# A two-layer token model: step sizes and input products of the state scan spread to its lanes by repeated DMA reads instead of PE matmuls, with other banks and shorter chains beside it

## The chip, the cores and the metric

One core of one Trainium2 chip. The metric is the device time of one execution in microseconds.

## What is computed

The input is 8 rows of 512 token ids. In the reference a row passes through five layers, each added to the running `h` (64 columns, fp32):

```python
h = tok(x)                      # gather of three tables, three gelu branches, fuse, layer norm
h = h + attn(layernorm(h))      # 4 heads of 16, softmax over 512 keys
h = h + moe(layernorm(h))       # shared expert and 8 experts of 256, top 2 of 8 weighted
h = h + mamba_block(layernorm(h))
h = h + moe2(layernorm(h))      # 8 experts of 128, top 2 of 8, softmax of the two logits
```

The state scan in `mamba_block` is the part that the change is named for. There are 128 channels d and 16 states n, 2048 lanes per row, and the scan runs over 512 steps:

```python
dt  = softplus(dt @ dt_proj_w.T + dt_proj_b)             # (512, 128)
dA  = exp(dt[..., None] * A)                             # (512, 128, 16)
dBu = dt[..., None] * Bs[:, :, None, :] * xi[..., None]
h   = a * h + bu ;  y = einsum('bdn,bn->bd', h, c)       # for each step
```

## The kernel before

Each row is taken through five stages: T (tokens), A (attention), B (first experts), C (scan), D (rest of the block, second experts). A sixth stream, E, holds the decays `dA` of C. Every engine runs its instructions in one fixed order, written out as strings (`ORDER`): each letter is one piece of that stage, and `turns` takes the next piece of the letter's stream. So the rows overlap as the strings say, and an engine whose next piece must wait does nothing else meanwhile. Buffers and PSUM banks are guarded by semaphores; PSUM is cut into T (1 bank), A (2), B (2), C (2) and D (1).

Stage C of one row, in the order of its steps:

- `ln3`, `inproj`, `conv`, `xproj`, `dtproj`, `softplus` give dt and, as `dd[:, 1]`, dt times the input (L891), both 128 channels x 512 steps in fp32.
- `dsplit` cuts both into three bf16 parts: ACT copies (L589, L593) and DVE subtractions (L897, L901). SP writes the parts to `d_scr` in DRAM (L344) and reads them back into `T` (L347), 96 rows with four channels' steps behind one another in each.
- 16 groups of 128 lanes (8 channels x 16 states). PE spreads dt to the lanes with a selecting matrix, `decay` (L1231, into C bank 0); ACT makes `dA` by an exponential (L600). PE spreads the input product likewise, `grp` (L1239, into C bank 1); DVE multiplies it with `Br` (L907) in place and scans (L913) into `hst`; POOL multiplies with `Cr` into `hc` (L445). The PE matmul of group k waits for the scan of group k-1, since they share a bank.
- `ysum` (L1248) adds the 16 states on PE, `yout` closes the stage.

Beside it stand the steps that the change also touches. `s2` (L1103) makes scores in one bank, and ACT takes exponentials (L527). `split` makes bf16 parts of q and k; SP writes them to `qk_scr` (L331) and reads them into QS and KS (L337, L340); for KS the source is repeated 3 times, 2 times and once. `router` picks two experts and makes weights, with a power on POOL (L423) and short DVE steps (L785 to L843). Each expert is up matmul, gelu, down matmul, weighted eviction in one set of banks (`up0`/`down0` L1195, L534, L1202, L858; `up1`/`down1` L1279, L618, L1286, L954). `gelus()` and `exps()` load ACT's function table when the function changes (L467).

## Time and profile before

| | us |
|---|---|
| median of 3 runs | 1121.38 (1117.88 to 1126.17) |
| the profiled execution | 1116.65 |
| its span, first to last instruction | 1114.0 |
| mean granted TensorE clock | 0.865 of 2.4 GHz |

PE is TensorE's matmul, PEld its weight load, DVE VectorE, ACT ScalarE, POOL GpSimd, SP SyncE; a q behind an engine's name is its queue, which issues DMAs. Times in the rows are us from the start of the span. Each engine's busy time leaves out waits, semaphores and the issue of DMAs. L907 is line 907 of the kernel before.

### The profile page before, as it was taken

The numbers are of one execution on the slowest core, as the hardware profiler recorded it, in microseconds if no ns is written. First come the engines' busy times: TensorE is split into PE (matmuls) and PEld (weight loads), VectorE is DVE, ScalarE is ACT, GpSimd is POOL, SyncE is SP. The second block draws the span as 40 slices with busy tenths as digits, with TensorE's granted clock in tenths as the row PEclk, the third lists the DMA queues.
The fourth block names the chain that finished last, engine by engine and source line by source line (L and its number), as shares of the span: only waits on it lengthen the run. The fifth ranks groups of instructions, "written<-read, shape, count | busy, mean of one in ns | idle before, by whom it ended". The sixth has DMA issues, their size and how long they took to land.

```text
span 1114.0 us, 14023 instructions
## 1 busy us (share of the span) xinstructions
PE 866.8 (78%) x5152; PEld 391.0 (35%) x5152; DVE 664.5 (60%) x1501; ACT 616.4 (55%) x938; POOL 380.2 (34%) x393
## 2 busy tenths in 40 slices
PE   4477687688889898888979888898797877577555
PEld 1233334342534344343434443344233422211221
DVE  3151532677476787786678767876774585466221
ACT  2114266575366857664788567865867472464111
POOL 6201311235413561363245323622451363144111
PEclk9978889698889999989999989998999887666555
DMA  4200200400201020120110101011000100100000
GB/s 141 49 5 12 55 1 1 110 1 1 54 6 52 1 59 29 29 43 12 34 29 1 49 26 32 7 43 58 1 1 5 58 1 5 56 1 0 5 0 5
DMA packets 19740, 30.07 MB, mean 27 GB/s; under 512 B 6104, under 2 KB 15832, under 8 KB 19544
## 3 DMA queue, kind: packets, MB, share of 16 engines
q1 hardware_dynamic: 18136, 26.69, 8.3%
q0 software_dynamic: 1536, 2.49, 1.7%
q8 instruction: 40, 0.66, 0.3%
q14 instruction: 28, 0.23, 0.1%
HBM read 18.69 MB, written 10.49 MB: 26 GB/s over the span
## 4 chain that ended last, share of the span: by engine, by line
PE 49%; ACT 19%; DVE 18%; issue 5%; DMA 5%; POOL 3%; SPq 1%; POOLq 0%; DVEq 0%; ACTq 0%
PE pB L1195 5%; PE pD L1279 5%; ACT L467 5%; PE pB L1202 4%; DVE hst L913 4%; DMA KS<-qk_scr 3%; PE pD L1286 3%; PE pC L1248 2%; ACT P L527 2%; ACT dA L600 2%; PE pA L1103 2%; PE pC L1239 2%; PE pA L1111 2%; ACT hid L534 2%; PE pA L1084 2%
## 5 line engine op out<-in xcount | busy, mean ns | idle before, releaser
L445 POOL TENSOR_TENSOR hc<-hst,Cr 128x512 f32<-128x512 f32 x128 | 163.7, 1279 | 154.4 <-DVE hst L913 154.4
L913 DVE TENSOR_TENSOR_SCAN hst<-dA,pC 128x512 f32<-128x512 f32 x128 | 155.9, 1218 | 4.6 <-ACT dA L600 1.8
L467 ACT ACT_TABLE_LOAD x113 | 145.0, 1283 | 2.7 <-PEq L1385 0.7
L534 ACT ACTIVATE hid<-pB,wts 128x512 f32<-128x512 f32 x144 | 90.9, 683 | 76.6 <-PE pB L1195 76.5
L403 POOL TENSOR_TENSOR ln_rs<-ln_ve,neg_half 128x4 f32<-128x4 f32 x56 | 59.2, 1057 | 213.5 <-DVE ln_ve L672 182.7
L907 DVE TENSOR_TENSOR pC<-pC,Br 128x512 f32<-128x512 f32 x128 | 89.0, 696 | 52.4 <-PE pC L1239 51.8
L740 DVE TENSOR_REDUCE nmax<-pA 128x1 f32<-128x512 f32 x128 | 84.5, 683 | 46.6 <-PE pA L1084 46.4
L437 POOL TENSOR_TENSOR acc<-acc,ye 128x256 f32<-128x256 f32 x56 | 43.0, 767 | 189.6 <-DVE ye L858 189.3
L600 ACT ACTIVATE dA<-pC,a_neg 128x512 f32<-128x512 f32 x128 | 87.9, 687 | 33.6 <-PE pC L1231 24.0
L618 ACT ACTIVATE hidb<-pD,wts 128x512 f32<-128x512 f32 x64 | 44.0, 687 | 112.0 <-PE pD L1279 111.6
L527 ACT ACTIVATE P<-pA 128x512 f32<-128x512 f32 x128 | 76.3, 596 | 43.4 <-PE pA L1103 42.9
L1202 PE MATMUL pB<-hid,wts 128*64 128x256 f32 x576 | 84.4, 417 | 18.3 <-ACT hid L534 18.2
L1195 PE MATMUL pB<-x,wts 64*128 64x256 f32 x576 | 89.9, 435 | 6.5 <-DVE ye L858 5.4
L1279 PE MATMUL pD<-xz,wts 128*128 128x512 f32 x128 | 85.1, 752 | 8.1 <-DVE yeb L954 6.9
L1103 PE MATMUL pA<-QS,KS 128*128 128x512 bf16 x128 | 53.7, 419 | 22.6 <-ACT P L527 20.0
L1231 PE MATMUL pC<-T,sel_dn 128*128 128x512 bf16 x128 | 52.9, 413 | 21.8 <-ACT dA L600 21.5
L1239 PE MATMUL pC<-T,sel_dn 128*128 128x512 bf16 x128 | 54.2, 423 | 20.0 <-DVE hst L913 19.5
L1195 PEld LDWEIGHTS pB<-x,wts 64*128 64x128 f32 x576 | 54.4, 204 | 40.0 <-DVE ye L858 16.5
L1084 PE MATMUL pA<-KS,QS 96*128 96x512 bf16 x128 | 49.9, 434 | 22.8 <-DMA KS<-qk_scr 15.9
L954 DVE SCALAR_TENSOR_TENSOR yeb<-pD,wts,mbc 128x256 f32<-128x256 f32 x64 | 30.6, 477 | 54.7 <-PE pD L1286 54.6
L1286 PE MATMUL pD<-hidb,wts 128*64 128x256 f32 x256 | 49.5, 471 | 17.0 <-ACT hidb L618 15.2
L858 DVE SCALAR_TENSOR_TENSOR ye<-pB,wts,mbc 128x256 f32<-128x256 f32 x64 | 30.7, 480 | 52.7 <-PE pB L1202 52.4
(246 smaller groups left out, 1419.3 us busy)
## 6 DMA issues: line engine op xcount, KB each, us to landing
d_scr<-hc SPq DMA_DIRECT2D x8, 768.0 KB, 3.7
T<-d_scr SPq DMA_DIRECT2D x8, 768.0 KB, 5.2
wts<-in_weights SPq DMA_DIRECT2D x1, 3184.0 KB, 10.3
qk_scr<-P SPq DMA_DIRECT2D x16, 192.0 KB, 2.8
QS<-qk_scr SPq DMA_DIRECT2D x8, 192.0 KB
KS<-qk_scr SPq DMA_DIRECT2D x8, 192.0 KB
QS<-qk_scr SPq DMA_DIRECT2D x8, 128.0 KB
KS<-qk_scr SPq DMA_DIRECT2D x8, 128.0 KB
```

The costliest lines, as they stand in the source:

```text
L445: g.tensor_tensor(hc[:, k, :], hst[:, k % 2, :], Cr[:, :], ALU.mult).then_inc(sem["hc_ready"], 1)
L467: nc.scalar.preload_act_table_set(name)
L527: act(P[:, k % 8, :], pA[:, 0, :], ACT.Exp, scale=DH ** -0.5).then_inc(sem["exp_done"], 1)
L534: act(hid[:, ch, :].rearrange("p (x c) -> p x c", x=2), pB[:, :, HALF * ch:HALF * ch + HALF], ACT.Gelu, bias=w("b1_0", cols=(2 * e + ch, 2 ...
L600: act(dA[:, k % 4, :], pC[:, 0, :], ACT.Exp, scale=a_neg[:, k:k + 1]).then_inc(sem["da_ready"], 1)
L740: v.tensor_reduce(nmax[:, 2 * n + i:2 * n + i + 1], pA[:, i, :], AX.X, ALU.max, negate=True).then_inc(sem["max_done"], 1)
L907: tt(pC[:, 1, :], pC[:, 1, :], Br[:, :], ALU.mult).then_inc(sem["dbu_ready"], 1)
L913: v.tensor_tensor_scan(hst[:, k % 2, :], dA[:, k % 4, :], pC[:, 1, :], 0.0, ALU.mult, ALU.add).then_inc(sem["scanned"], 1)
L1195: last = mm(pB[:, x_, HALF * ch:HALF * ch + HALF], w("w1_0", half(x_), (at, at + 128)), x2[half(x_), :], start=True, stop=True)
L1202: last = mm(pB[half(x_), 0, 0:HALF], w("w2_0", cols=(64 * (2 * e + ch), 64 * (2 * e + ch) + 64)), hid[:, ch, HALF * x_:HALF * x_ + HALF], ...
L1279: mm(pD[:, 0, :], w("w1_1", cols=(128 * e, 128 * e + 128)), x6z[:, :, :], start=True, stop=True).then_inc(sem["hid1_done"], 1)
L1286: last = mm(pD[half(x_), 0, 0:HALF], w("w2_1", cols=(64 * e, 64 * e + 64)), hidb[:, e % 2, HALF * x_:HALF * x_ + HALF], start=True, stop=True)
```

## The change

- dt and the product are no longer split. SP writes each, in fp32, to `d_scr` (2, 128, 512), and then issues 32 reads per row: one for each of 16 groups and each of the two. Each read fills a tile of 128 lanes x 512, 256 KB; the source is 8 channels, each row repeated 16 times. Rings of 4 tiles (`RA`, `RX`) stand for `dA` and the new `dX`. ACT takes the exponential in place; the DVE product reads `dX` and writes one of the two C banks by turns, one group ahead of the scan. The lanes of a group are now 8 neighbouring channels' (`a_log`, `sel_y` follow).
- Banks by row: in row 0 scores go round three banks and the first experts round two pairs of banks; the last row has two pairs too; the second experts of the last two rows go round two banks, and the last row's masks round four; `ysum` of the last row goes to an A bank.
- Short chains: the router weights come from a tanh on ACT, (1 + t)/2 and (1 - t)/2, in place of the power on POOL, an addition, a reciprocal and a product; the three-way splits of the masks and of the maxima lose one step or two by subtracting into bf16 at once.
- All five order strings are written anew.

```diff
+RA, RX = 4, 4
...
-    d_scr = nc.dram_tensor("d_scr", (2, 3, 128, S), bf16, kind="Internal").ap()
+    d_scr = nc.dram_tensor("d_scr", (2, 128, S), fp32, kind="Internal").ap()
...
+        def score_banks(b):
+            return [A0, B0, B1] if b == 0 else [A0]
+        def expert_pairs(b):
+            return [pB, pC] if b == 0 else [pB, pA] if b == LAST else [pB]
+        def y_bank(b):
+            return A0 if b == LAST else C0
+        def moe_banks(b):
+            return [D0, T0] if b >= LAST - 1 else [D0]
+        def mask_banks(b):
+            return [A0, A1, B0, B1] if b == LAST else [D0]
...
+            def spread(i, k):
+                return (d_scr[i].rearrange("(q a j) c -> a q j c", q=4, a=4)[k // 4, k % 4].unsqueeze(1).to_broadcast([8, NS, S]))
+            def softplus(b):
+                for i, v in enumerate(("dt", "dx")):
+                    sp_.wait_ge(sem[v + "_ready"], nth(v + "_ready", b))
+                    sp_.dma_start(d_scr[i], dd[:, i, :]).then_inc(sem[v + "_out"], 16)
+                    yield
+            def decay(b, k):
+                if k == 0:
+                    sp_.wait_ge(sem["dt_out"], nth("dt_out", b))
+                if k >= RA:
+                    sp_.wait_ge(sem["scanned"], nth("scanned", b, k - RA + 1))
+                sp_.dma_start(dA[:, k % RA, :], spread(0, k)).then_inc(sem[f"dt_in{k % RA}"], 16)
+            def grp(b, k):
+                if k == 0:
+                    sp_.wait_ge(sem["dx_out"], nth("dx_out", b))
+                if k >= RX:
+                    sp_.wait_ge(sem["dbu_ready"], nth("dbu_ready", b, k - RX + 1))
+                sp_.dma_start(dX[:, k % RX, :], spread(1, k)).then_inc(sem[f"dx_in{k % RX}"], 16)
...
-            turns("SP", {"split": split, "dsplit": dsplit, "turn": store})
+            turns("SP", {"split": split, "softplus": softplus, "decay": decay, "grp": grp, "turn": store})
...
-                a.wait_ge(sem["dt_spread"], nth("dt_spread", b, k + 1))
-                if k >= 4:
-                    a.wait_ge(sem["scanned"], nth("scanned", b, k - 3))
-                act(dA[:, k % 4, :], pC[:, 0, :], ACT.Exp, scale=a_neg[:, k:k + 1]).then_inc(sem["da_ready"], 1)
+                a.wait_ge(sem[f"dt_in{k % RA}"], nth(f"dt_in{k % RA}", b, 16 * (k // RA) + 16))
+                act(dA[:, k % RA, :], dA[:, k % RA, :], ACT.Exp, scale=a_neg[:, k:k + 1]).then_inc(sem["da_ready"], 1)
...
-                tt(pC[:, 1, :], pC[:, 1, :], Br[:, :], ALU.mult).then_inc(sem["dbu_ready"], 1)
-                yield
+                if k >= 2:
+                    v.wait_ge(sem["scanned"], nth("scanned", b, k - 1))
+                v.wait_ge(sem[f"dx_in{k % RX}"], nth(f"dx_in{k % RX}", b, 16 * (k // RX) + 16))
+                tt(pC[:, k % 2, :], dX[:, k % RX, :], Br[:, :], ALU.mult).then_inc(sem["dbu_ready"], 1)
+            def grp(b, k):
+                if k == 0:
+                    dbu(b, 0)
+                    yield
+                if k + 1 < GROUPS:
+                    dbu(b, k + 1)
+                    yield
...
+            def router(n):
+                def fn(b):
+                    gelus()
+                    a.wait_ge(sem[f"r{n}"], nth(f"r{n}", b, NT + 1))
+                    act(ex2[:, n, :], dlt[:, n, :], ACT.Tanh, scale=-0.5).then_inc(sem[f"e{n}"], 1)
...
-            def decay(b, k):
-                if k == 0:
-                    pe.wait_ge(sem["dstack_in"], nth("dstack_in", b))
-                else:
-                    pe.wait_ge(sem["da_ready"], nth("da_ready", b, k))
-                mm(pC[:, 0, :], sel_dn[:, k % 4, :], T[:, 0, S * (k // 4):S * (k // 4) + S], start=True, stop=True).then_inc(sem["dt_spread"], 1)
-
-            def grp(b, k):
-                if k == 0:
-                    pe.wait_ge(sem["cr_ready"], nth("cr_ready", b))
-                    pe.wait_ge(sem["dstack_in"], nth("dstack_in", b))
-                else:
-                    pe.wait_ge(sem["scanned"], nth("scanned", b, k))
-                mm(pC[:, 1, :], sel_dn[:, k % 4, :], T[:, 1, S * (k // 4):S * (k // 4) + S], start=True, stop=True).then_inc(sem["dx_spread"], 1)
...
+                    mm(ring[k % len(ring)], KS[:, h, 128 * kt:128 * kt + 128], QS[:, h, :], start=True, stop=True).then_inc(sem["s2_done"], 1)
```

The first 100 pieces of SP's order, before (40 in all) and after (304):

```
-        "AAAAAACCAACCAADCCAADCCAADCCAADCCDCCDCCDD"
+        "AAAACCCEEECCCCECCECECECECECECECECECECEEAAAADCCCEEECCCCECCECECECECECECECECECECEEAACCCEEEECCCCCCECECEC"
```

## Rows read from the trace of the kernel before

**Rows 1.** Page, part 1: busy time, share and instructions of each engine.
```profile
PE 866.8 (78%) x5152; PEld 391.0 (35%) x5152; DVE 664.5 (60%) x1501; ACT 616.4 (55%) x938; POOL 380.2 (34%) x393
```

**Rows 2.** Stretches: us, busy PE PEld DVE ACT POOL, clock, DMA share, GB/s.
```profile
227.80:275.80 48.00, 40.53 (x254) 15.42 (x254) 38.85 (x54) 32.28 (x49) 22.96 (x20) 0.93 0.00 1
...
350.50:401.10 50.60, 43.84 (x281) 17.48 (x279) 40.80 (x57) 38.64 (x58) 29.14 (x28) 1.00 0.07 16
...
401.10:456.40 55.30, 50.26 (x351) 26.10 (x347) 40.72 (x118) 33.82 (x56) 16.91 (x18) 1.00 0.17 45
...
727.10:783.60 56.50, 46.93 (x316) 25.13 (x308) 39.65 (x128) 34.17 (x52) 13.18 (x15) 0.94 0.15 43
...
977.80:1025.40 47.60, 35.15 (x115) 9.72 (x119) 34.05 (x41) 28.34 (x35) 23.93 (x22) 0.63 0.00 1
...
1025.40:1114.00 88.60, 53.10 (x181) 19.71 (x173) 15.53 (x58) 12.67 (x23) 12.19 (x14) 0.54 0.01 3
```

**Rows 3.** Groups of instructions by line, whole span.
```profile
L913 DVE TENSOR_TENSOR_SCAN hst<-dA,pC 128x512 f32<-128x512 f32 x128 | 155.9, 1218 | 4.6 <-ACT dA L600 1.8
...
L907 DVE TENSOR_TENSOR pC<-pC,Br 128x512 f32<-128x512 f32 x128 | 89.0, 696 | 52.4 <-PE pC L1239 51.8
...
L1239 PE MATMUL pC<-T,sel_dn 128*128 128x512 bf16 x128 | 54.2, 423 | 20.0 <-DVE hst L913 19.5
```

**Rows 4.** Timeline of DVE and of SP's queue, row 4, ahead of its burst.
```profile
661.39 0.69 DVE L891 TENSOR_TENSOR hc<-hc,u 128x512 f32<-128x512 f32 x1
...
665.51 0.37 SPq L344 DMA_DIRECT2D d_scr<-hc  x1
...
669.20 0.34 SPq L347 DMA_DIRECT2D T<-d_scr  x1
...
680.18 1.22 DVE L913 TENSOR_TENSOR_SCAN hst<-dA,pC 128x512 f32<-128x512 f32 x1 [0.30 <-ACT dA L600]
```

**Rows 5.** Instructions of line 340: duration in ns, min, median, max.
```profile
L340 SPq DMA_DIRECT2D KS<-qk_scr x24: 408/682/855, 50.3 to 728.4; - x24
```

**Rows 6.** Stretches within the KS loads (3 and 2 copies) and the T load; columns as rows 2.
```profile
53.80:55.80 2.00, 1.60 (x2) 0.29 (x2) 0.00 (x0) 0.35 (x1) 0.00 (x0) 1.00 0.19 61
...
56.40:57.40 1.00, 0.00 (x0) 0.00 (x0) 0.00 (x0) 0.49 (x1) 0.00 (x0) 1.00 0.13 53
...
216.30:220.50 4.20, 4.05 (x36) 1.90 (x36) 2.20 (x4) 1.94 (x2) 0.00 (x0) 0.50 0.75 206
```

**Rows 7.** Page, part 6: DMA issues, count, KB each, us to landing.
```profile
d_scr<-hc SPq DMA_DIRECT2D x8, 768.0 KB, 3.7
...
out_h<-outs SPq DMA_DIRECT2D x16, 64.0 KB, 1.7
```

**Rows 8.** Stretches of row 0: score exponentials, experts 1 to 8; columns as rows 2.
```profile
79.50:100.70 21.20, 14.25 (x57) 4.12 (x57) 1.25 (x4) 10.03 (x17) 4.85 (x6) 0.70 0.10 15
...
135.10:179.60 44.50, 35.66 (x218) 16.66 (x218) 15.56 (x31) 30.71 (x42) 6.11 (x8) 0.88 0.00 1
```

**Rows 9.** Chain that ended last, experts of the last row: start, us, what.
```profile
1095.79 2.09 PE pD L1279 x2
...
1098.64 1.14 PE pD L1286 x4
...
1100.35 2.09 PE pD L1279 x2
```

**Rows 10.** Instructions of lines 840 and 907 on DVE: ns min, median, max.
```profile
L840 DVE TENSOR_TENSOR mk_r<-mk_r,mk x16: 169/192/1290, 120.0 to 1069.2; 128x32 f32<-128x32 f32 x16
...
L907 DVE TENSOR_TENSOR pC<-pC,Br x128: 677/699/700, 226.8 to 1023.4; 128x512 f32<-128x512 f32 x128
```

**Rows 11.** Timeline of DVE and POOL within the burst of row 4.
```profile
686.72 1.22 DVE L913 TENSOR_TENSOR_SCAN hst<-dA,pC 128x512 f32<-128x512 f32 x1
...
688.02 1.27 POOL L445 TENSOR_TENSOR hc<-hst,Cr 128x512 f32<-128x512 f32 x1 [1.98 <-DVE hst L913]
...
688.05 1.29 DVE L840 TENSOR_TENSOR mk_r<-mk_r,mk 128x32 f32<-128x32 f32 x1
```

More of the change, by code:

```diff
@@ L97, with steps_of @@
 }
+LAST = NB - 1
+def steps_of(stage, row):
+    if stage == "B" and row in (0, LAST):
+        two = [f"{step}0_{e}" for e in range(0, 8, 2) for step in ("up", "up+", "down", "down+")]
+        two = [(name.replace("+", "").split("_")[0] + f"_{int(name.split('_')[1]) + 1}") if "+" in name else name for name in two]
+        return STAGES["B"][:5] + two[:4] + ["mask0"] + two[4:] + ["up0_8", "down0_8"]
+    if stage == "D" and row >= LAST - 1:
+        return (STAGES["D"][:STAGES["D"].index("up1_0")] + ["up1_0", "up1_1", "mask1", "down1_0"]
+                + [name for e in range(2, E) for name in (f"up1_{e}", f"down1_{e - 1}")] + ["down1_7", "turn"])
+    return STAGES[stage]
 STREAMS = "TABCED"
@@ L151 @@
+        "EEDD"
     ),
@@ L300, in pieces @@
                 for row in range(NB):
-                    for step in STAGES[stage]:
+                    for step in steps_of(stage, row):
                         kind, _, n = step.partition("_")
@@ L455, in _ @@
             steps = {f"ln{j}b": rstd(j) for j in range(NLN)}
-            steps |= {"gather": gather, "router0": router(0), "router1": router(1), "down0": down0, "grp": grp, "down1": down1}
+            steps |= {"gather": gather, "down0": down0, "grp": grp, "down1": down1}
             turns("Pool", steps)
@@ L1194, in up0 @@
                         at = F0 * e + 128 * ch
-                        last = mm(pB[:, x_, HALF * ch:HALF * ch + HALF], w("w1_0", half(x_), (at, at + 128)), x2[half(x_), :], start=True, stop=True)
+                        last = mm(bank[:, x_, HALF * ch:HALF * ch + HALF], w("w1_0", half(x_), (at, at + 128)), x2[half(x_), :], start=True, stop=True)
                 last.then_inc(sem["hid0_done"], 1)
             def down0(b, e):
+                pairs = expert_pairs(b)
+                bank = pairs[e % len(pairs)]
                 pe.wait_ge(sem["gelu0"], nth("gelu0", b, 2 * e + 2))
@@ L1201, in down0 @@
                     for x_ in range(2):
-                        last = mm(pB[half(x_), 0, 0:HALF], w("w2_0", cols=(64 * (2 * e + ch), 64 * (2 * e + ch) + 64)),
-                                  hid[:, ch, HALF * x_:HALF * x_ + HALF], start=(ch == 0), stop=(ch == 1), skip_group_check=True)
+                        last = mm(bank[half(x_), 0, 0:HALF], w("w2_0", cols=(64 * (2 * e + ch), 64 * (2 * e + ch) + 64)),
+                                  hid_of(b, e)[:, ch, HALF * x_:HALF * x_ + HALF], start=(ch == 0), stop=(ch == 1), skip_group_check=True)
                 last.then_inc(sem["w2_0_done"], 1)
@@ L1247, in ysum @@
                     for s in range(4):
[L1248 removed]
+                        last = mm(y_bank(b)[32 * s:32 * s + 32, :], sel_y[:, r, :], hc[:, 4 * r + s, :], start=(r == 0), stop=(r == 3))
                 last.then_inc(sem["y_sum"], 1)
```

273 lines of the change are left out of this document (120 added, 153 removed).

## The prediction

> **What bounds the kernel now.** The page of the profile comes first: PE is busy for 866.8 of 1114.0 us, DVE for 664.5, ACT for 616.4 [rows 1]. No engine is full, so averages don't settle it. The next view is the table of stretches, cut at the first and last scan of each row. It shows that the kernel is a train of eight bursts (16 scans each, 42 to 51 us long, 47.1 us in the mean) and rests between them of 49 to 75 us [rows 2]. In the bursts and rests of rows 0 to 4 PE is busy for 81 to 92% of the time; in the last burst for 35.15 of 47.60 us, and behind it for 53.10 of 88.60 us. From the first scan of row 1 (350.5) to that of row 7 (977.8) there are six periods of 104.6 us. So in the middle PE is nearly full and the row's own chain (C) is nearly gapless; at both ends only the chain counts.
>
> Inside a burst a group costs 47.1/16 = 2.9 us. Its own DVE work is 0.70 (product L907) and 1.22 (scan L913), together 1.92 us; the rest is the round through PE (two spreading matmuls of 0.42 us, one bank for each kind) and other rows' work on DVE [rows 3]. The last thing ahead of a burst is the handing over: in row 4 the input product ends at 662.1, the pieces are written to DRAM at 665.5, read back at 669.2 and the first scan starts at 680.2 [rows 4]. From the product's end to the end of the last scan (727.1, where rows 2 begin the rest) pass 65.0 us. I take this 65 as the unit of the C chain (62 to 73 us in the eight rows).
>
> **The spread: what is removed.** Per row 32 matmuls go from PE, 13.4 us [rows 3]; with the three-way split go four ACT copies and four DVE subtractions of 512 columns; one bank wait per group goes. PE then has no part in a burst's round: product k+1 is issued ahead of scan k, in two banks by turns. DVE alone would need 16 x 1.92 = 31 us.
>
> **What is added.** 32 DMAs per row of 256 KB (128 packets of 2 KB), each issued by SP, each for one lane tile. Issue: a broadcast read of this kind holds SP for 0.68 us at the median [rows 5], so 1.4 us for a pair; this hides under the pair's own transfer. Transfer: no row shows this DMA, so it is bounded by the nearest ones. The KS loads are reads with a repeated outer dimension too, of 3 copies and of 2. While they run, 0.19 and 0.13 of the 16 engines are busy, that is 3.0 and 2.1 engines: as many as copies. They move 61 and 53 GB/s, 20.1 and 25.5 GB/s an engine [rows 6]. The read of T, with 96 rows outermost, keeps 0.75 of 16 busy at 206 GB/s, 17.2 an engine [rows 6]. The new source has an outer dimension of 8 rows, each repeated 16 times. By the pattern of the KS rows it runs on 8 engines, 16 packets on each. At 25.5, 20.1 and 17.2 GB/s a packet takes 80, 102 and 119 ns, a DMA 1.28, 1.63 and 1.91 us, and the pair of one group 2.6, 3.3 and 3.8 us. I take 2.9, between the two KS rows, since they are the same sort of read and only the number of engines lies elsewhere. The Trainium skill has this as a rule (page "DMA: Bandwidth & Descriptors", section "Why a DMA increments its semaphore by 16 and not by 1"): the number of engines is the largest up to 16 that divides the slowest dimension of both sides. It gives 8 here, and the trace agrees with it on KS (3.0 and 2.1 engines); if it did not hold, the transfer would not be the bound.
>
> So the burst is paced by the DMA queue at 2.9 us a group, not by DVE: 46.4 us instead of 47.1. The rings of four tiles are enough for that pace: from a scan's end to its slot's refill pass two issues (1.4), up to two transfers (2.9), start and landing (1.7, what a store of 64 KB takes in all [rows 7]) and the exponential (0.7), 6.7 us, against three groups of 2.9.
>
> The handing over shrinks. After dt is ready there is one write of 256 KB (between the 3.7 us of d_scr's 768 KB and the 1.7 of the store: 3.2), an issue of 0.7, start and landing 1.7, 32 DMAs of 1.45 us, and product and scan of the last group, 0.7 + 1.2: 54 us, where the chain has 65 now (69.8, 72.5, 66.8, 69.5, 65.0, 62.4, 66.9, 65.3 by row). The saving is 8 to 18 us a row, if what stands behind it can use it.
>
> **What moves.** DVE is busy for 38.9 to 46.0 us in the bursts of rows 0 to 4 [rows 2], of which 30.6 are the burst's own; 8 to 15 us are other rows' work. In the new written order of DVE the bursts hold 0.5 to 3.6 us of it in rows 1 to 6. So some 8 us per row move into the rests, where DVE was busy for about 70% of the time: 8/0.7 = 11 us each. In the waits for a transfer DVE can't take up anything else, since its order is fixed. Rows 1 to 4: saved 18.5 + 12.8 + 15.5 + 11.0 = 58, paid 4 x 11 = 44, net -14 us. Rows 5 to 7 have less to move and PE is less full: 8.4 + 12.9 + 11.3 = 33, of which I take 26. PE's 13.4 us a row are not counted again: they are the room in which this happens.
>
> SP's order: the waits of `split` (for the attention rows' pieces) now stand between the DMAs of two rows. A late `split` would hold the next spread, and a late spread the next `split`. In the order they stand after the last pair of a burst, so I cost this at nothing; uncovered, it is the 2.9 us round of qk_scr once a row.
>
> **Banks by row, short chains.** Row 0: the score exponentials come every 1.33 us in a stretch where PE is busy 14.25 of 21.20 us; three banks can give 7 us. Experts in pairs: 44.5 us with PE busy 35.66, at most 8 us [rows 8]. But the new DVE order puts the burst of row 0 ahead of nearly all expert work of row 1: between the two bursts stand 84 us of DVE work, by instruction count times duration, against 53 before. The rests of rows 1 to 4 (the first and the last in rows 2) took 237.2 us for 189 us of work counted so, 1.25 for one. Row 0 would scan from 227.8 - 15 - 11 = 202 on, and row 1 from 202 + 46 + 84 x 1.25 = 353, as now (350.5). I count 0 for the front (bounds -25 and +15). End: in the last two rows two banks serve the experts. One expert takes 4.56 us now, of which PE has 2.09 + 1.15 [rows 9]: 3.3 us with two banks, 8 x 1.25 = 10 us; the four mask banks save about 4, the shorter router (tanh on ACT for a power on POOL and three DVE steps, two casts) 2: -16 us. Table loads fall from 113 to 95, 18 x 1.28 = 23 us of ACT, which is not the bound; nothing.
>
> **Sum.** 1116.65 (the profiled execution; span 1114.0) - 14 - 26 - 16 = 1060.7. The median of the runs is 4.7 us higher, 1065.
>
> **Another cost, of a port.** The new product reads dX and Br, both in SBUF. Small DVE operations with two SBUF inputs that meet a running hc product of POOL take that product's whole time: L840 takes 0.19 us at the median and up to 1.29, and L907, with one input in PSUM, never passes 0.70 [rows 10]; the long L840 starts with the 1.27 us product on POOL and ends with it [rows 11]. The Trainium skill says the same ("SBUF — State Buffer", section "Who interferes with whom"): such a pair excludes each other for the whole instruction. Whoever starts first wins. POOL starts 0.08 us after the scan's end (686.72 + 1.22 to 688.02); a waiting DVE instruction whose tile is there should start sooner, without the way to another engine. When the tile comes late, POOL is in possession, and the round becomes 0.08 + 1.27 + 0.70 + 1.22 + 0.07 = 3.3 us; then tiles pile up and the next rounds take 1.95. On average it stays at the queue's 2.9: I count 0, with 3.3 as the upper end.
>
> **Rivals.**
> (1) The spread runs on all 16 engines, or ahead of need: 256 KB at 206 to 275 GB/s is 1.0 to 1.3 us, a pair near DVE's 1.95. For it: nothing in the rows but the DVE time alone, 31 us a burst; the rule on engines has no row with 8 copies. Against: KS. The chain loses another 15 us a row, then PE sets the period: (43.84 + 50.26 - 13.4)/0.9 = 90 instead of 105.9. About 985 us.
> (2) The other side: the queue is slower than what it replaces. At T's rate the pair takes 3.8 us, +0.9 x 128 = +115, 1180 us. It decides from 3.35 us a pair on (1065 + 0.45 x 128 = 1121). For it: T, with as many bytes in flight, had 17.2 GB/s an engine, and eight engines read the same 16 KB again and again. Against: both KS rows, which also re-read.
> (3) The port: POOL is always first, 3.3 us a group: +0.4 x 128 = +51, 1118 us. For it: tiles that come late. Against: the backlog that follows.
>
> **How the numbers follow.** Forecast 0.52 (1065; its own range 1025 to 1110), rival (1) 0.15, (2) 0.20, (3) 0.13. Between 2.6 and 3.3 us a pair the sum moves from 1027 to 1116; with the tails of (1) and (2) the range is 985 to 1150. One per cent, 11 us, is about what a measurement can tell here. Faster by more: 0.46 of the forecast, 0.15, 0.02 of (3), 0.63. Within: 0.04 + 0.02 + 0.07 = 0.13. Slower: 0.02 + 0.18 + 0.04 = 0.24.
>
> **What would show it.** In the changed profile: DMA at about half of 16 engines and 160 to 200 GB/s in the bursts, a scan every 2.9 us with DVE waiting for dX (a scan every 2.0 us: rival 1; every 3.3 us with products of up to 1.9 us: rival 3; 3.8 us: rival 2). The chain from dt to the last scan near 54 us. PE's busy time lower by about 105 us. Experts of the last row every 3.3 us. The forecast is wrong if the rests, and not the bursts, change by more than 10 us a row, or if the first scan of row 1 is not near 350.

## The result, and the profile after

The changed kernel takes 1159.24 us (median of 4 runs, 1146.52 to 1176.04), the kernel before beside it 1123.23: ratio 1.0288, 95% interval 1.0189 to 1.0388. It is slower by 3% (2 to 4%), where 1065 us, 5% faster, was forecast. Medians here and below include executions that took over 1.5% more than the fastest of their kernel (here 1176.04), and the ratios leave them out. The profiled execution took 1157.23 us with a span of 1155.4, to set against 1116.65 and 1114.0.

First the page of the changed kernel: part 1 as in [rows 1], the main queue of part 3 (packets, MB, share of 16 engines), part 4, and groups of part 5.

```profile
PE 801.4 (69%) x4878; PEld 379.6 (33%) x4896; DVE 643.4 (56%) x1428; ACT 578.9 (50%) x904; POOL 408.9 (35%) x372
...
q1 hardware_dynamic: 47320, 85.42, 21.9%
...
PE 34%; DMA 30%; ACT 13%; DVE 11%; issue 6%; SPq 4%; POOL 3%; POOLq 0%; DVEq 0%; ACTq 0%
...
L934 DVE TENSOR_TENSOR_SCAN hst<-dA,pC 128x512 f32<-128x512 f32 x128 | 155.3, 1214 | 45.4 <-ACT dA L635 41.0
L635 ACT ACTIVATE dA<-dA,a_neg 128x512 f32<-128x512 f32 x128 | 91.6, 721 | 150.9 <-DMA dA<-d_scr 150.4
...
L506 ACT ACT_TABLE_LOAD x95 | 121.9, 1283 | 2.4 <-PEq L1409 0.7
```

PE is busy for 65 us less and the span is 41 us longer. Transfers now make 30% of the last chain, and ACT idles 150.4 us ahead of the exponentials of the scan, for the spread step sizes.

The table of stretches, cut at first and last scan as in [rows 2]: the rest behind row 0, the burst of row 1 and the rest behind it, the burst of row 4 and the rest behind it, the last burst and the end.

```profile
228.00:365.50 137.50, 117.41 (x834) 59.66 (x840) 72.25 (x214) 81.65 (x129) 33.79 (x40) 0.94 0.15 40
365.50:406.60 41.10, 21.43 (x71) 6.32 (x71) 29.95 (x34) 22.08 (x35) 26.44 (x16) 0.52 0.43 162
406.60:476.30 69.70, 59.41 (x462) 33.44 (x459) 42.78 (x133) 38.47 (x64) 16.35 (x19) 0.89 0.21 61
...
716.10:759.40 43.30, 24.12 (x124) 8.46 (x125) 32.63 (x37) 22.85 (x34) 26.66 (x18) 0.57 0.43 161
759.40:839.50 80.10, 65.59 (x423) 33.02 (x423) 43.28 (x130) 44.42 (x72) 17.48 (x20) 0.90 0.16 47
...
1050.90:1092.90 42.00, 25.07 (x93) 6.95 (x92) 35.45 (x58) 24.69 (x32) 27.77 (x20) 0.62 0.43 157
1092.90:1155.40 62.50, 36.81 (x174) 16.04 (x173) 15.94 (x58) 13.12 (x25) 12.63 (x15) 0.77 0.02 5
```

Six of the eight bursts are shorter (41.1 for 50.6 us in row 1, 43.3 for 46.9 in row 4, 42.0 for 47.6 in row 7), those of rows 0 and 5 are longer (49.2 for 48.0, 47.8 for 42.5), and the end is shorter (62.5 for 88.6). Every rest is longer: 69.7 for 55.3 behind row 1, 80.1 for 56.5 behind row 4, and 137.5 behind row 0, where 74.7 stood between the bursts (275.8 to 350.5). In the burst of row 1 PE is busy for 21.43 us where it was for 43.84, at a granted clock of 0.52 (mostly its lower level, 1.2 GHz) where it had 1.00.

One steady group of the burst of row 1 in the timeline:

```profile
387.05 1.22 DVE L934 TENSOR_TENSOR_SCAN hst<-dA,pC 128x512 f32<-128x512 f32 x1 [0.72 <-ACT dA L635]
...
388.30 0.57 SPq L390 DMA_DIRECT2D dA<-d_scr  x1
388.31 0.70 DVE L921 TENSOR_TENSOR pC<-dX,Br 128x512 f32<-128x512 f32 x1
388.35 1.77 POOL L484 TENSOR_TENSOR hc<-hst,Cr 128x512 f32<-128x512 f32 x1 [0.90 <-DVE hst L934]
388.93 0.72 ACT L635 ACTIVATE dA<-dA,a_neg 128x512 f32<-128x512 f32 x1 [1.48 <-DMA dA<-d_scr]
...
389.74 1.22 DVE L934 TENSOR_TENSOR_SCAN hst<-dA,pC 128x512 f32<-128x512 f32 x1 [0.73 <-ACT dA L635]
```

A scan every 2.69 us (387.05 to 389.74), each one released by an exponential that waited for its transfer: two transfers of 1.34 us make the group.

Rows 0 and 5 have another pace, 3.4 to 3.5 us a group. A stretch of row 0 in that pace and one of row 1 in the steady one:

```profile
193.00:204.00 11.00, 1.07 (x10) 1.07 (x12) 6.35 (x7) 5.24 (x6) 5.91 (x4) 0.50 0.53 152
380.00:391.00 11.00, 4.91 (x13) 0.72 (x13) 7.93 (x10) 5.58 (x10) 7.08 (x4) 0.50 0.52 196
```

The DMA engines are as busy in both (0.53 and 0.52 of 16, some eight engines without a pause), but they move 152 GB/s instead of 196: the transfers themselves are slower there. x7 comes back to this.

The sums over all rows, from the first and last scans in each profile, are what the experiments are read by ("start" is up to the first scan, "end" from the last one on; us):

| kernel | start | 8 bursts | 7 rests | end | span |
|---|---|---|---|---|---|
| before | 228 | 376 | 421 | 89 | 1114.0 |
| after | 179 | 340 | 574 | 63 | 1155.4 |

So start and end give back 75 us and the bursts 37, and the rests take 153.

### The profile page after: what moved, and what is told of

Read it like the earlier page. It is cut to its first block, busy times and chain, and to the rows that moved or that the text cites. A ratio compares the mean times of both kernels' runs of the same rounds, so it can differ in the third digit from the quotient of the medians.

```text
span 1155.4 us, 13632 instructions
## 1 busy us (share of the span) xinstructions
PE 801.4 (69%) x4878; PEld 379.6 (33%) x4896; DVE 643.4 (56%) x1428; ACT 578.9 (50%) x904; POOL 408.9 (35%) x372
## 4 chain that ended last, share of the span: by engine, by line
PE 34%; DMA 30%; ACT 13%; DVE 11%; issue 6%; SPq 4%; POOL 3%; POOLq 0%; DVEq 0%; ACTq 0%
DMA dA<-d_scr 16%; DMA dX<-d_scr 6%; DMA KS<-qk_scr 4%; ACT L506 3%; DVE hst L934 3%; PE pB L1235 3%; PE pB L1226 3%; PE pD L1302 3%; PE pA L1107 2%; PE pC L1267 2%; ACT hid L573 2%; PE pD L1310 1%; DMA qk_scr<-P 1%; ACT dA L635 1%; DMA rows<-in_table,ids_c 1%
## 5 line engine op out<-in xcount | busy, mean ns | idle before, releaser
L484 POOL TENSOR_TENSOR hc<-hst,Cr 128x512 f32<-128x512 f32 x128 | 208.7, 1631 | 158.1 <-DVE hst L934 155.0
L635 ACT ACTIVATE dA<-dA,a_neg 128x512 f32<-128x512 f32 x128 | 91.6, 721 | 150.9 <-DMA dA<-d_scr 150.4
L449 POOL TENSOR_TENSOR ln_rs<-ln_ve,neg_half 128x4 f32<-128x4 f32 x56 | 59.5, 1065 | 273.2 <-DVE ln_ve L707 244.5
L921 DVE TENSOR_TENSOR pC<-dX,Br 128x512 f32<-128x512 f32 x128 | 98.7, 771 | 35.5 <-DMA dX<-d_scr 32.1
L573 ACT ACTIVATE hid<-pB,wts 128x512 f32<-128x512 f32 x128 | 80.9, 683 | 68.2 <-PE pB L1226 67.9
L1302 PE MATMUL pD<-xz,wts 128*128 128x512 f32 x112 | 75.3, 759 | 15.7 <-DVE yeb L977 13.9
L1226 PE MATMUL pB<-x,wts 64*128 64x256 f32 x512 | 76.1, 418 | 5.3 <-DVE ye L878 2.7
L1107 PE MATMUL pA<-KS,QS 96*128 96x512 bf16 x128 | 50.6, 443 | 25.4 <-DMA KS<-qk_scr 23.5
L1310 PE MATMUL pD<-hidb,wts 128*64 128x256 f32 x224 | 41.0, 448 | 36.9 <-ACT hidb L653 32.4
L492 POOL TENSOR_TENSOR accb<-accb,yeb 128x256 f32<-128x256 f32 x48 | 38.3, 797 | 67.3 <-DVE yeb L977 67.3
L1235 PEld LDWEIGHTS pB<-hid,wts 128*64 128x64 f32 x512 | 34.3, 149 | 66.6 <-ACT hid L573 43.8
L1127 PEld LDWEIGHTS pA<-QS,KS 128*128 128x128 bf16 x118 | 12.2, 104 | 127.7 <-ACT P L566 115.8
```

What stands on the lines that cost most here:

```text
L484: g.tensor_tensor(hc[:, k, :], hst[:, k % 2, :], Cr[:, :], ALU.mult).then_inc(sem["hc_ready"], 1)
L573: act(hid_of(b, e)[:, ch, :].rearrange("p (x c) -> p x c", x=2), expert_pairs(b)[e % len(expert_pairs(b))][:, :, HALF * ch:HALF * ch + HAL ...
L635: act(dA[:, k % RA, :], dA[:, k % RA, :], ACT.Exp, scale=a_neg[:, k:k + 1]).then_inc(sem["da_ready"], 1)
L921: tt(pC[:, k % 2, :], dX[:, k % RX, :], Br[:, :], ALU.mult).then_inc(sem["dbu_ready"], 1)
L1107: mm(pA[:, i, :], QS[0:96, h, 128 * (n // 2):128 * (n // 2) + 128], KS[0:96, h, :], start=True, stop=True).then_inc(sem["s1_done"], 1)
L1226: last = mm(bank[:, x_, HALF * ch:HALF * ch + HALF], w("w1_0", half(x_), (at, at + 128)), x2[half(x_), :], start=True, stop=True)
```

## Experiments

The medians, with the ratio to the kernel before measured in the same job and its 95% interval, and the sums as above:

| run | median us | ratio | start | bursts | rests | end |
|---|---|---|---|---|---|---|
| x1 16 engines | 1081.54 | 0.9685 (0.9636 to 0.9733) | 176 | 278 | 553 | 69 |
| x2 before, DMA spread | 1185.59 | 1.0621 (1.0575 to 1.0667) | 229 | 456 | 398 | 88 |
| x3 before, short chains | 1120.96 | 1.0013 (0.9986 to 1.0041) | 229 | 380 | 421 | 86 |
| x4 both, old orders | 1253.91 | 1.1194 (1.1161 to 1.1227) | 235 | 505 | 426 | 88 |
| x5 one copy, rests | 1155.5 | 1.0315 (1.0253 to 1.0377) | 185 | 321 | 582 | 65 |
| x6 one copy, bursts | 1145.43 | 1.0262 (1.0167 to 1.0357) | 180 | 322 | 576 | 65 |
| x7 six buffers | 1139.1 | 1.0176 (1.0102 to 1.025) | 178 | 321 | 572 | 64 |
| x8 as x2, 16 engines | 1174.55 | 1.0511 (1.043 to 1.0592) | 234 | 442 | 403 | 89 |
| x9 cut attention | 1142.01 | 1.0178 (1.0137 to 1.022) | 179 | 320 | 564 | 66 |
| x10 cut experts, stage B | 1131.92 | 1.0101 (1.0038 to 1.0164) | 177 | 318 | 567 | 64 |
| x11 cut experts, stage D | 1137.32 | 1.0103 (1.0052 to 1.0155) | 178 | 329 | 569 | 67 |
| x12 after, PE spread | 1234.47 | 1.0975 (1.0915 to 1.1036) | 186 | 376 | 603 | 65 |
| x13 experts in bursts | 1142.1 | 1.0184 (1.0094 to 1.0274) | 179 | 343 | 552 | 66 |
| x14 as x13, 16 engines | 1106.17 | 0.9873 (0.9805 to 0.9942) | 176 | 326 | 535 | 65 |
| x15 as x1, six buffers | 1081.66 | 0.9641 (0.9573 to 0.9709) | 176 | 277 | 562 | 65 |
| x16 as x13, front earlier | 1141.56 | 1.0176 (1.0112 to 1.024) | 179 | 342 | 556 | 64 |
| x17 three copies, rests | 1200.83 | 1.0721 (1.0639 to 1.0802) | 196 | 320 | 617 | 62 |
| x18 three copies, bursts | 1167.42 | 1.0442 (1.0361 to 1.0523) | 188 | 330 | 577 | 65 |

**x1.** The lanes of a tile ordered state first; the weights' columns, the logarithms and the summing selector follow.

```diff
-  ...[k // 4, k % 4].unsqueeze(1).to_broadcast([8, NS, S]))
+  ...[k // 4, k % 4].unsqueeze(0).to_broadcast([NS, 8, S]))
```

> The changed kernel, with the lanes of the scan ordered state first, so that the broadcast source of a spread has 16 as its slowest dimension and not 8. Nothing else moves. Theory A (displacement: the written orders keep the bursts nearly free of other rows' work, so each us by which the DMA pace stretches a burst is lost, and the rests are bound by PE for themselves): a spread DMA falls from 1.34 us towards 0.7, the bursts from a mean of 42.5 us to 31-35, the rests stay within 3 us each of 137, 70, 94, 72, 80, 71, 51; time about 1157 - 8 x 9 = 1085 (1070 to 1105). Rival B (the transfers' latency and the wait of SP set the pace, not the rate of 8 engines): group pitch stays at 2.7 to 3.5 us, 1150 to 1160. Rival C (the rests are what PE's total and its clock leave over, and a shorter burst only makes a longer rest): bursts 31-35, rests longer by as much, 1145 to 1160.

1081.54 us: theory A's number, with bursts of 29 to 39 us. The burst of row 2 in the changed kernel, then that burst and the rest behind it in x1:

```profile
476.30:512.30 36.00, 18.79 (x69) 3.67 (x69) 29.30 (x32) 18.56 (x31) 26.76 (x16) 0.57 0.47 173
```

```profile
442.40:471.70 29.30, 17.88 (x74) 3.66 (x77) 28.37 (x33) 20.38 (x34) 26.71 (x16) 0.65 0.77 214
471.70:563.30 91.60, 80.18 (x561) 44.42 (x553) 51.46 (x152) 49.24 (x84) 26.17 (x31) 0.91 0.21 48
```

And on its page:

```profile
L635 ACT ACTIVATE dA<-dA,a_neg 128x512 f32<-128x512 f32 x128 | 90.8, 719 | 64.1 <-DMA dA<-d_scr 63.6
```

The engines' share rises from 0.47 to 0.77, DVE is busy for 28.37 of 29.30 us, and the rest behind is 91.6 us where it was 93.5. Of the 79 us of span 62 come from the bursts; so the pace of the transfers was lost time. Some 18 of the 62 are the slow pace of rows 0 and 5 in the profiled execution of the changed kernel; x5 and x6, with the same transfers, don't have it. (The rule of the Trainium skill that the prediction used, "DMA: Bandwidth & Descriptors", section "Why a DMA increments its semaphore by 16 and not by 1", gives 16 engines for a slowest dimension of 16 and 8 for 8. In steady groups the share is 0.96 here (452 to 466 us) and 0.52 in the changed kernel, 15.4 and 8.3 engines; the trace agrees.) Theory A had the bursts right. Of the rests it said that each stays within 3 us; two don't (61.4 for 69.7 behind row 1, 75.6 for 80.1 behind row 4), and all seven take 21 us less. What it says of the orders x2 contradicts.

**x2, x3, x4 and x8.** The parts of the change under the written orders of the kernel before. x2 takes the spreading products and the split away and puts the spreads into SP's order; x3 has the short chains alone; x4 both; x8 is x2 with 16 engines.

```diff
-                tt(pC[:, 1, :], pC[:, 1, :], Br[:, :], ALU.mult)
+                v.wait_ge(sem[f"dx_in{k % RX}"], ...)
+                tt(pC[:, 1, :], dX[:, k % RX, :], Br[:, :], ALU.mult)
```

> The kernel before with the DMA spread alone: its own written orders of PE, ACT, DVE and POOL, its banks and its long chains; the split and the spreading products are gone, SP's order gets the spreads, the input product stays in one PSUM bank and waits for the scan before it. Theory A (displacement by the new orders is what cost, the spread by DMA itself is good): bursts of 43 to 48 us as before, the chain from dx to the first scan 10 us shorter, PE 14 us a row lighter, rests no longer than before's: 1060 to 1095, faster than before. Rival D (the spread by DMA itself is what costs, because the queue's pace of 2.7 to 3.5 us a group and its waits replace a pace of 3.1): 1123 or more.

> The kernel before with the short chains alone (the two splits of the masks and maxima with fewer steps, the routers' weights by a tanh on ACT instead of a power on POOL with a reciprocal), in before's written orders, spreading by PE, banks as before. All theories: the chains are short and their work small, 1 to 3 us a row where they lie on the path: 1105 to 1123. If this alone is slower than before by over 1%, part of the loss is not the orders' but the chains' (a tanh on ACT that waits for the router and holds the queue).

> The code of the changed kernel (DMA spread with its product one group ahead, short chains) under the written orders of the kernel before; the extra banks of rows 0, 6 and 7 are left out, since those orders can't hold them. Theory A (displacement by the new orders): the sum of the gains of the two parts, 1050 to 1090, rests within 5 us of before's 75, 55, 65, 60, 57, 60, 49. Rival D (the spread by DMA costs by itself): 1123 to 1160. Rival E (PE's clock: with the spreading products gone PE is idle in the bursts and runs at 1.2 GHz there and after them, whatever the orders): rests longer than before's by over 5 us each, granted clock near 0.81, 1110 to 1150.

> The second experiment (DMA spread alone in the written orders of the kernel before) with the lanes state first, so that a transfer runs on 16 engines. Theory J (its 66 us over the kernel before come from exponentials that wait for transfers at 2.7 to 3.5 us a group and hold back, in ACT's written order, what other rows need; DVE waited 10 us at a time for them): the holes of 9 to 13 us in the bursts go to under 5, bursts 45 to 50 us, 1080 to 1120. Rival K (the written orders of before don't fit any spread without PE): 1150 or more, holes of 8 us and more remain.

x3 shows no difference: the chains are worth 0 us within its interval, in the old orders. x2 (1185.59 us) and x4 (1253.91) are slower than before and slower than the changed kernel, so theory A, as it blamed the orders alone, falls, and D has x2. x4 lies above the range of every theory. It is 68 us slower than x2, though the chains cost nothing in x3; beside them it adds the product one group ahead, by which each scan stands one place later in the old order of DVE. That this is the cause is not shown. The rests of x2 are shorter than before's, 398 for 421 us, but its bursts 80 us longer. The timeline of x2 within the burst of row 1 has the reason:

```profile
378.10 0.71 ACT L607 ACTIVATE dA<-dA,a_neg 128x512 f32<-128x512 f32 x1
378.83 1.28 ACT L482 ACT_TABLE_LOAD   x1
380.12 0.69 ACT L625 ACTIVATE hidb<-pD,wts 128x512 f32<-128x512 f32 x1
...
381.93 0.48 DVE L958 SCALAR_TENSOR_TENSOR yeb<-pD,wts,mbc 128x256 f32<-128x256 f32 x1 [9.86 <-PE pD L1281]
```

DVE has done nine scans at its faster pace and then, next in its order, waits 9.86 us for an expert of row 0, whose Gelu stands in ACT's order behind the 16 score exponentials of row 3. Those take 25.1 us from the first to the last start, where they took 20.0: ACT's order has exponentials of the scan between them, and these wait for transfers, up to 1.88 us each. Between two such places scans come every 1.99 us and nothing is gained. 16 engines take only 14 of 80 us from the bursts (x8), and in every row two scans still stand 8 to 13 us apart: rival K. The old orders can't use a faster spread; the new ones can (x1).

**x12.** The other corner: all of the change but the DMA spread. The split and the spreading products go back in, in the changed kernel's orders.

> The changed kernel without its DMA spread: its written orders, banks and short chains stay, the step sizes and input products are split in three and spread by PE as in the kernel before (those pieces put into the orders at the times at which the changed kernel's exponentials and products ran; the product no longer runs one group ahead). Theory O (the transfers at 8 engines are what the change pays for): bursts 45 to 50 us, but the exponentials no longer wait: 1090 to 1125. Rival P (the new orders with bursts of their own are what costs, whatever spreads): 1150 or more.

1234.47 us: rival P. With x2 this makes the change a square, in spans: 1114.0 for the old orders with PE spreading, 1171.4 for the old ones with DMA, 1231.0 for the new ones with PE, 1155.4 for the new ones with DMA (1076.4 on 16 engines). The new orders have long rests with either spread (603 and 574 us), the old ones short rests (421 and 398). The rests go with the orders, and the banks written for them; what the spread decides is the bursts. The rests of before, of x12 and of the changed kernel, summed (us, then busy PE, PEld, DVE, ACT, POOL):

```profile
sum 421.20, PE 354.91 PEld 183.06 DVE 254.33 ACT 239.42 POOL 104.40; mean PE 50.70 PEld 26.15 DVE 36.33 ACT 34.20 POOL 14.91
```

```profile
sum 603.50, PE 487.42 PEld 250.06 DVE 315.71 ACT 326.53 POOL 136.95; mean PE 69.63 PEld 35.72 DVE 45.10 ACT 46.65 POOL 19.56
sum 574.30, PE 478.77 PEld 250.27 DVE 302.32 ACT 319.78 POOL 137.62; mean PE 68.40 PEld 35.75 DVE 43.19 ACT 45.68 POOL 19.66
```

The square is not quite clean. The product does not run one group ahead in x12, and its pieces stand where the others ran, so its 376 us of bursts are an upper value. And with the changed kernel's own code under the old orders, x4 in place of x2, the second corner is 1254.2 us, with rests of 426.

**x7 and x15.** Six buffers for the step sizes, at 8 and at 16 engines.

```diff
-RA, RX = 4, 4
+RA, RX = 6, 4
```

> The changed kernel with 6 buffers for the spread step sizes, not 4 (still 8 engines a transfer). Theory H (the stretches of 3.4 to 3.5 us a group in rows 0 and 5 are a round: scan, issue by SP, transfer, exponential, scan, over four buffers): they fall to the pace of the queue, 2.7 us, and those two bursts from 49 and 48 us to 40 to 42; the others stay: 1140 to 1150. Rival I (3.4 us is what the queue does when both transfers run at once): no change, 1155 to 1162.

> The first experiment (16 engines a transfer) with six buffers for the step sizes: the base of the fourteenth. At 16 engines the groups already run at the pace of DVE, 1.86 us, so the round over four buffers binds little: 1075 to 1082.

The bursts of rows 0 and 5 take 39.6 and 40.7 us here, 49.2 and 47.8 in the changed kernel, and the other six stay within 1.3, as theory H says. But the buffers are not what did it. x5 and x6 have four and take 38.8 and 40.3, 38.7 and 40.3 in these rows. x18 has six, and its row 0 takes 49.3 us, at 3.4 to 3.5 us a group; so does row 3 of x11, 47.0. The stretch of x18:

```profile
203.00:213.00 10.00, 0.28 (x4) 0.28 (x6) 6.35 (x7) 4.44 (x6) 4.90 (x4) 0.50 0.52 151
```

Again the DMA engines are as busy as in the steady pace and move 151 GB/s for 196. A round over too few buffers would leave them idle part of the time. So theory H falls, and rival I is right in that it is the transfers that are slow; why they are in some executions, both at once or otherwise, stays open. The 20 us between the medians of x7 and the changed kernel are then not shown to come from the buffers. At 16 engines nothing changes.

**x5, x6, x17 and x18: what PE work costs where.** A score product is issued two or four times into its own bank, of the first pass (in the rests) or the second (in the bursts, from row 3 on).

```diff
+                    for _ in range(3):  mm(pA[:, i, :], QS[0:96, h, ...], KS[0:96, h, :], start=True, stop=True)
                     mm(pA[:, i, :], QS[0:96, h, ...], KS[0:96, h, :], start=True, stop=True).then_inc(sem["s1_done"], 1)
```

> The changed kernel with each first-pass score product of PE issued twice into the same bank (16 more a row, 0.44 us each in its trace), nearly all of them in the rests. Theory F (the rests are bound by PE, which is busy 84 to 88% of them, and that is where the work that the bursts no longer hold has gone): 16 x 0.44 = 7 us a row come on top, 40 to 56 us in all, 1195 to 1215. Rival G (the rests are bound by chains between engines and PE only looks busy): the copies hide beside the maxima on DVE, 0.69 us each against 0.44: 1155 to 1175.

> The changed kernel with each second-pass score product issued twice (16 more a row, 0.45 to 0.5 us), of which those of rows 3 to 7 lie in the bursts, where PE idles half of the time at a granted clock of 0.52 to 0.65, and those of rows 0 to 2 outside. Theory F: 80 of them are free, 48 cost at most 0.45 each: 1155 to 1180. Rival E (the clock that the idle bursts lose is what stretches the rests): granted clock in bursts 3 to 6 rises to 0.8 or more, the rests behind them shrink by 3 us or more each, 1130 to 1150.

> Base: the seventh experiment (1139 us). Each first-pass score product is issued four times, 48 more a row, 21 us at 0.44 us each as they stand in its rows. Theory U (a rest is as long as the PE work that the order puts into it: 0.15 to 0.19 us for each PE instruction of a rest, before and after alike, so 1005 more of them make the rests' 153 us): the slack of a single copy is used up, the rests grow by 10 to 18 us each, 1210 to 1265. Rival V (PE is filled by what can't be reached faster anyway, the chains set the rests): +4 us a row at most, 1145 to 1175.

> Same base. Each second-pass score product four times, 48 more a row; those of rows 3 to 7 lie in the bursts of rows 1 to 5. Theory U: in the bursts PE has room (it idles 45% of them), so rows 1 to 5 lose 0 to 4 us a burst and only rows 0 to 2, whose second pass lies outside, lose up to 15 each: 1150 to 1190, clearly under x17. Rival V: both add about the same, within 10 us of x17.

(In the kernel the three copies are three lines.) One copy is inside the scatter of its base. By their times x5 has rival G's range and x6 rival E's, against theory F; but E's signs are absent (the clock of the bursts of rows 3 to 6 is 0.86, 0.69, 0.63 and 0.57, and the rests behind don't shrink by its 3 us each). The profiled execution of the changed kernel had slow transfers in rows 0 and 5; those of x5 and x6 did not, so x7 is the fairer base for both. Three copies tell: +62 us in the median for those in the rests, +28 for the others, 18 and 11 of these in the start. 1200.83 lies between the ranges of U and V, 1167.42 in U's. The burst of row 4 and the rest ahead of it, first in x7, then in x17, then in x18:

```profile
699.40:743.00 43.60, 24.45 (x125) 8.47 (x125) 31.59 (x37) 22.85 (x34) 27.18 (x18) 0.58 0.43 160
625.70:699.40 73.70, 62.22 (x397) 31.25 (x397) 43.09 (x132) 42.29 (x68) 16.04 (x18) 0.91 0.15 45
```

```profile
755.30:799.50 44.20, 23.65 (x132) 8.27 (x131) 31.88 (x37) 23.15 (x35) 26.66 (x18) 0.65 0.43 160
672.40:755.30 82.90, 73.64 (x445) 36.82 (x445) 43.88 (x131) 42.40 (x68) 16.05 (x18) 0.90 0.12 40
```

```profile
727.20:771.10 43.90, 28.34 (x168) 10.39 (x168) 31.76 (x37) 23.91 (x37) 27.22 (x18) 0.78 0.43 160
654.60:727.20 72.60, 63.05 (x402) 31.83 (x402) 42.73 (x131) 41.35 (x65) 16.46 (x18) 0.93 0.14 46
```

In x17 this rest has 11.4 us more PE work and is 9.2 longer; over all rests 53 us of PE work (486 to 539) cost 45. In x18 the burst has 3.9 us more and is 0.3 longer; the bursts of rows 1 to 7 take 280 us, 281 in x7 and in x17, with some 20 us more of PE work in them. (That of row 0 is 10 longer, by its slow transfers.) Added PE work costs 0.84 us a us in a rest and, up to these 20 us, nothing in a burst. The clock of the bursts rose with it (0.58 to 0.78 in row 4) and the rest behind did not shrink, so rival E falls. Theory U has the direction and the place right; its 10 to 18 us a rest were too many. One reason is its unit: a copy stands in the rows at 0.41 us, but records of neighbouring products overlap, and 384 of them add some 70 us of busy PE, 0.18 each.

**x9, x10 and x11: one stage cut.** The columns that the expectations name are left out in rows 2 to 6, so these kernels compute something else.

> Base: the kernel of the seventh experiment (six buffers for the step sizes, 1139 us). In rows 2 to 6 the second score pass computes 64 of 512 columns in each product and exponential, the rest is left out: 16 steps a row, each shorter by about 0.35 us on PE and 0.38 us on ACT. Theory L (the rows' attention stages, back to back in one pair of banks, set the pace: a row's begins 2 to 10 us after the row before has ended its own, and the bursts stretch it, because its exponentials queue on ACT behind those of the scan, which wait for transfers, and its closing steps on DVE stand between scans): 5 x 10 = 50 us fewer, 1080 to 1095. Rival M (the written orders tie all stages; no one of them is the pace): 15 to 30 us fewer, 1110 to 1125. Rival N (the bursts' and rests' own chain from expert stage to scan is the pace): under 15 us, 1125 to 1140.

> Same base. In rows 2 to 6 the first products and the Gelus of the nine experts of the first expert stage compute a quarter of their columns, the rest is left out: some 1.2 us fewer an expert, 11 us a row, 55 in all on that stage's own chain. Theory L: that stage runs beside the attention of the next row and only the shared queues feel it: 1120 to 1138. Rival M: 1105 to 1125. Rival N (the chain expert stage, scan, next expert stage is the pace): 1080 to 1095.

> Same base. In rows 2 to 6 the first product and the Gelu of the eight experts of the second expert stage compute a quarter of their columns, the rest is left out: some 1.2 us fewer an expert, 10 us a row, 50 in all. Theory L: nothing waits for that stage before the last rows: 1125 to 1140. Rival M: 1110 to 1125.

1142, 1132 and 1137 us, against 1139: x9 refutes L, x10 refutes N for the expert stage, and none gave the 15 to 30 us of M. The timeline of ACT in x9, within the burst of row 2, shows why a cheaper exponential gives nothing:

```profile
474.49 0.72 ACT L642 ACTIVATE dA<-dA,a_neg 128x512 f32<-128x512 f32 x1 [1.84 <-DMA dA<-d_scr]
475.12 0.20 ACT L573 ACTIVATE P<-pA 128x64 f32<-128x64 f32 x1
477.17 0.72 ACT L642 ACTIVATE dA<-dA,a_neg 128x512 f32<-128x512 f32 x1 [1.84 <-DMA dA<-d_scr]
```

It takes 0.20 us now, then ACT waits 1.84 for the next transfer: the second pass is carried through the burst at the queue's pace. The cuts were also smaller than I had written: PE's busy time in the rests fell by 6, 11 and 15 us, at 0.84 no more than 5 to 12, and the rests fell by 8, 5 and 3. That is the opposite order of PE's savings, and all three are as small as the scatter between executions.

**x13, x14 and x16: work put back into the bursts.** Only letters of the written orders move. In x13 and x14, 21 experts of stage B of rows 2 to 6, which stood behind the burst of the row before, go between its scans; x16 also has the front of C of rows 2 and 4 earlier.

> Base: the kernel of the seventh experiment (1139 us). Only the written orders of PE, ACT, DVE and POOL change: of the first expert stage of rows 2 to 6 the two to five experts that stand behind the scan burst of the row before are put between its scans (21 in all), as the kernel before has them. Theory Q (a rest is what is left of the next row's expert stage at the end of the burst, 16 to 34 us, plus that row's own front chain to its first scan, 43 to 63 us; work is cheap anywhere else): rests 1 to 5 from 69, 93, 74, 79, 76 us to 52 to 65, the bursts 2 to 6 us longer for the table loads (two of 1.28 us an expert) that the exponentials then wait for: 1080 to 1105. Rival R (the queues of the rests are full, with PE busy 85% of them, so the other stages' work fills the gap): rests shorter by under 5 us each, bursts longer, 1135 to 1160.

> The same moves of the experts with the lanes state first (16 engines a transfer) and six buffers. Theory Q: some 40 us under the first experiment's 1081.5: 1030 to 1060. Rival R: 1075 to 1095.

> The thirteenth experiment (1142 us, experts put into the bursts) with one more change of the written orders: in rows 2 and 4 the steps from the third normalisation to the softplus stand earlier, near the places that row 7 has them at behind the end of the burst before. In the thirteenth the rests ahead of rows 2 and 4 still took 68.6 and 69.1 us though the experts had ended by the end of the burst; row 7, with the same start, takes 49.6. Theory S (the front chain waits in the queues behind other rows' steps that stand ahead of it): these two rests 8 us or more shorter each, the next rests longer by part of it, 1125 to 1140. Rival T (the chain is what it is there, other steps don't hold it): within 3 us, 1138 to 1148.

Rival R, and in x14 beyond its range: against x7 the rests give 20 us and the bursts take 22; at 16 engines, against x15, 27 and 49. (Five rests were to be shorter by under 5 us each; they are by 0.3 to 8.8.) PE is busy for 41 us less in the rests of x13 and 39 in those of x14. So PE work taken out of the rests is worth 0.49 and 0.69 us a us, not the 0.84 that added work costs. The stretch of the burst of row 4 in x13, and the table loads on its page:

```profile
711.30:754.90 43.60, 30.25 (x203) 12.87 (x203) 33.16 (x41) 38.02 (x51) 28.99 (x21) 0.80 0.43 160
```

```profile
L506 ACT ACT_TABLE_LOAD x131 | 168.1, 1283 | 3.0 <-PEq L1409 0.7
```

PE had room in this burst, and it took 78 more instructions in no more time. Over all rows ACT fills: it is busy for 247 us of the bursts, where x7 has 183, since an expert between exponentials brings its Gelus and reloads its table (131 loads for 95, 36 x 1.28 = 46 us). That this is what lengthens them is argued, not shown: the burst of row 3 grew most, from 37.6 to 49.3 us, with ACT busy for 0.64 of it and two scans 11.7 us apart. In x16 the rest ahead of row 2 is 67.5 us (68.6 in x13), that ahead of row 4 75.0 (69.1): theory S falls, and the 3 us of T hold for the first alone.

## Why the prediction was wrong

**The bursts: right.** Eight engines, one DMA in 1.34 us (1.45 forecast; 256 KB in 1.34 us on 8 engines is 24 GB/s each, near the KS rows' 25.5 and 20.1), a pair in 2.69 (2.9), a share of 0.43 to 0.49 and 136 to 173 GB/s over a burst. Bursts of 42.5 us in the mean (46.4), since the tiles that come ahead of the first scan run at 1.86. The chain from dx to the last scan is 50.7 to 54.2 us in six rows, 54 forecast; in rows 0 and 5 it is 62.6 and 62.8, at 3.4 to 3.5 us a group. The rings were enough, as forecast (x7); it is rival (2), a queue slower than 3.35 us a pair, that came in these two bursts: 152 GB/s over 8.5 engines is 18 GB/s each, near T's 17.2. Rival (1) was priced at 985 and x1 put it at 1081.5, as far off as the forecast itself: the fault lies in what both share. PE's busy time fell by 65 us for the 105 forecast.

**"What moves": the step that failed.** It had 8 us of DVE work a row moving into the rests at 11 us each, which with the savings made six periods of some 100 us. They are (1050.9 - 365.5)/6 = 114.2 us, against 104.6 before. The 8 us were about right: DVE's busy time in the rests rose from 254 to 302 us, 7 a rest. But I counted the wrong engine. The bursts of before held 1814 PE instructions, 256 of them spreads; those of after hold 772, and the start 657 for 884. The thousand others stand in the rests: 3276 for 2277, a busy PE for 479 us for 355. At the 0.84 of x17 these 124 us cost 104 of the 153 by which the rests grew, at the 0.49 of x13 only 61. So it is shown that the loss comes with the orders (x12); PE's work accounts for 40 to 70% of it. A rest takes 0.185 us a PE instruction before and 0.175 after, so in both kernels it is close to as long as the PE work in it. "PE's 13.4 us a row are the room in which this happens" was wrong in kind: that room lies in the bursts, where the new orders put nothing, and not in the rests, where PE is busy 82% of the time and more in all but the last. The prediction had said what would prove it wrong, "if the rests, and not the bursts, change by more than 10 us a row"; they changed by 22 in the mean.

**The front: mis-sized.** The first scan came at 178.8 us (202) and that of row 1 at 365.5 (353): 137.5 us between the bursts, 834 PE instructions where 451 stood. Counted by DVE it was 84 x 1.25.

**The end: right, and more.** 62.5 us for 88.6, -26 where -16 was forecast. The experts come every 2.30 us (3.3 forecast, 4.56 before). Part of that is no bank but the clock: the two up products take 1.13 us where they took 2.09, at a granted clock of 1.00 (1143.4 to 1149.6) where before had 0.50 (1080 to 1110), so in part this is luck.

**The rest of the terms.** The short chains are worth nothing (x3). Table loads cost nothing as forecast, but may be why the bursts can't be filled (x13). The port: in steady groups POOL starts 0.04 us behind the product and takes 1.77 us for the 1.27 of [rows 11]; the product takes its 0.70, so 0 was nearly right while POOL has 2.7 us a group. POOL was first for 11 of the 128 products, which took 9 us more in all.

**What stays open.** 49 of the rests' 153 us are not accounted for by PE work at 0.84, and 92 at 0.49. Neither the experts' place, nor the front's, nor the attention's length moved them by more than 27 us, and no single wait was found that does. Whether other orders could use the free half of PE in the bursts at less cost to ACT wasn't tried.

The change as made is a loss; with its lanes state first it takes 0.9685 of the time before (0.9636 to 0.9733), the fastest of all these kernels together with x15.

## What to carry to other kernels

In a train of bursts and rests, count for each stretch the instructions of the engine that is fullest in the rests, before and after; work that leaves a stretch where that engine has room for one where it hasn't cost half to most of its time here, though its total fell. A hand-written order and the pace it was written for belong together: test a new spread and a new order together, and each corner of the square if you want to know which one pays. For a broadcast read look first at how many DMA engines it runs on; here the order of two dimensions was worth 79 us of span between the profiled executions, some 68 by the ratios to the kernel before. And when an edit seems to cure a slow stretch, look for that stretch in the other profiles with and without the edit: here it came with six buffers and stayed away with four.

## What was not expected of the hardware

A product of POOL (`hc`) and a DVE product whose two inputs lie in SBUF run one behind the other, though their records overlap: the second is recorded as started, and is longer. The durations of the two lines in the changed kernel (ns: least, median, most):

```profile
L484 POOL TENSOR_TENSOR hc<-hst,Cr x128: 1261/1769/1784, 180.1 to 1092.9; 128x512 f32<-128x512 f32 x128
...
L921 DVE TENSOR_TENSOR pC<-dX,Br x128: 679/700/1792, 176.4 to 1088.2; 128x512 f32<-128x512 f32 x128
```

POOL's 1.27 us become 1.77 when DVE is first; where POOL is first, it is DVE's product that goes up to 1.79. In steady groups POOL's product ends 1.11 us after DVE's, 0.15 less than it takes alone; with POOL first DVE's ends 0.55 us after POOL's, also 0.15 less than alone. So all of the second but 0.15 us comes after the end of the first. The Trainium skill ("SBUF — State Buffer", section "Who interferes with whom") has such a pair exclude each other for the whole instruction, and the trace agrees.

And the same reads ran one row at 2.69 us a group or at 3.5 in different executions of the same order (row 0 of x5 and of the changed kernel), the DMA engines as busy in both, with 196 and 152 GB/s. What sets it was not found.
